# Cross-attention with an FP4 feed-forward: the order of turned weights and key pieces in two groups

### What does this kernel compute?

```python
def _L0_xattn_ref(q, k, v, wq, bq, wk, bk, wv, bv, wo, bo):
    qh, kh, vh = (proj(q, wq, bq), proj(k, wk, bk), proj(v, wv, bv))
    scores = jnp.einsum('bhqd,bhkd->bhqk', qh, kh) / jnp.sqrt(jnp.float32(D_K))
    probs = jax.nn.softmax(scores, axis=-1)
    ctx = jnp.einsum('bhqk,bhkd->bhqd', probs, vh)
    concat = ctx.transpose(0, 2, 1, 3).reshape(B, S, D_MODEL)
    return concat @ wo.T + bo
...
def _L0_ffn_ref(x, w_gate, w_up, w_down):
    gate = fp4_linear(x, w_gate)
    y = fp4_linear(x, w_up)
    h = jax.nn.silu(gate) * y
    return fp4_linear(h, w_down)
x = x + _L0_xattn_ref(_layernorm(x, axis=-1), ctx_1024, ctx_1024, ...)
x = x + _L0_ffn_ref(_layernorm(x, axis=-1), ...)
```

### Which lines change?

In groups 1 and 2 the second turned weight moves from second place to the end, behind both key pieces. The bookkeeping of what last used a bank follows: groups 2 and 3 start after a turned weight in every batch. Groups 0 and 3 keep their pieces, and in the last batch groups 1 and 2 have no key pieces.

```diff
     pieces = {0: [("K", 0), ("V", 0), ("K", 1), ("V", 1), ("V", 2), ("V", 3), ("V", 4), ("V", 5)],
-              1: [("T", 0), ("T", 1), ("K", 0), ("K", 1)],
-              2: [("T", 2), ("T", 3), ("K", 0), ("K", 1)],
+              1: [("T", 0), ("K", 0), ("K", 1), ("T", 1)],
+              2: [("T", 2), ("K", 0), ("K", 1), ("T", 3)],
               3: [("K", 0), ("K", 1)]}[g]
...
                     left[1 - before] = ((k_split, b * (2 * G) + 2 * AHEAD), (v_ready, b * NCH + NCH),
-                                        (wT_ready, b * W_BATCH + 2) if last else
-                                        (k_split, b * (2 * G) + (2 * (1 + AHEAD) + 2)),
-                                        (wT_ready, b * W_BATCH + 4) if last else
-                                        (k_split, b * (2 * G) + (2 * (2 + AHEAD) + 2)))[g]
+                                        (wT_ready, b * W_BATCH + 2), (wT_ready, b * W_BATCH + 4))[g]
```

### What did one profiled run look like?

One profiled execution on the slowest core, in us unless ns is written; L12 is line 12 of the kernel. 1 busy time (PEld: TensorE's weight loads), 2 busy tenths in 40 slices (PEclk: granted clock), 3 DMA queues, 4 the chain that ended last, 5 costly groups with the idle time before them and its releaser, 6 DMA issues. The chain is left out here.

```text
span 1147.2 us, 21074 instructions
## 1 busy us (share of the span) xinstructions
PE 1057.7 (92%) x7004; PEld 862.6 (75%) x7004; DVE 810.9 (71%) x1232; ACT 516.0 (45%) x964; POOL 533.6 (47%) x435
## 2 busy tenths in 40 slices
PE   5977999999999999999999998387999999999997
PEld 5876777678677787776777775266888888888885
DVE  6946687778787876877777776589666666666643
ACT  3432554554645645545556445354333333333321
POOL 4011755754656647547657456425343334333311
PEclk9988999999999999999999999699999999999998
DMA  8566265264453562543535517611111122211000
GB/s 281 182 185 172 49 174 142 79 167 111 115 162 96 169 163 76 159 119 93 163 97 146 153 36 261 216 42 47 55 56 59 61 67 69 67 63 55 28 19 27
DMA packets 93213, 128.48 MB, mean 112 GB/s; under 512 B 13680, under 2 KB 52976, under 8 KB 93168
## 3 DMA queue, kind: packets, MB, share of 16 engines
q1 hardware_dynamic: 93168, 127.90, 38.7%
HBM read 63.53 MB, written 27.23 MB: 79 GB/s over the span
## 5 line engine op out<-in xcount | busy, mean ns | idle before, releaser
L911 DVE TENSOR_REDUCE mx<-max_banks 112x1 f32<-112x752 f32 x256 | 236.1, 935 | 65.5 <-PE max_banks L1018 63.7
L857 ACT ACTIVATE probs<-score_bank 125x448 f32<-125x448 f32 x384 | 203.3, 542 | 85.9 <-PE score_bank L1039 81.1
L1018 PE MATMUL max_banks<-kstack,qstack 96*112 96x376 f32 x512 | 144.2, 363 | 14.7 <-DVE mx L911 11.4
L1039 PE MATMUL score_bank<-qstack,kstack 98*125 98x224 f32 x768 | 152.8, 287 | 2.7 <-DMA qstack<-mrow 1.5
L1039 PEld LDWEIGHTS score_bank<-qstack,kstack 98*125 98x125 f32 x768 | 131.3, 190 | 22.8 <-ACT probs L857 7.9
L95 PE MATMUL gu_banks<-w_hi,yT_hi 128*128 128x512 f32 (+1 forms) x336 | 126.0, 375 | 3.8 <-DVE raw_buf L1508 3.8
L97 PE MATMUL gu_banks<-w_hi,yT_lo 128*128 128x512 f32 (+1 forms) x336 | 124.7, 371 | 0.0
L1018 PEld LDWEIGHTS max_banks<-kstack,qstack 96*112 96x112 f32 x512 | 75.8, 178 | 63.1 <-issue 35.5
L768 POOL TENSOR_TENSOR half_sum<-probs 125x448 f32<-125x448 f32 x64 | 73.5, 1149 | 103.0 <-ACT probs L857 103.0
L1162 PE MATMUL side_bank<-probs,v_sb 125*32 125x224 f32 x1536 | 99.9, 366 | 10.1 <-ACT v_sb L881 10.1
L760 POOL TENSOR_TENSOR half_sum<-probs 125x672 f32<-125x672 f32 x32 | 57.4, 1793 | 97.5 <-ACT probs L857 97.5
(11 more groups left out here) (134 smaller groups left out, 2422.4 us busy)
## 6 DMA issues: line engine op xcount, KB each, us to landing
kstack<-kT_hi SPq DMA_DIRECT2D x256, 93.8 KB, 2.2
raw_buf<-ctxT SPq DMA_DIRECT2D x8, 1500.0 KB, 7.2
kstack<-kT_lo SPq DMA_DIRECT2D x128, 93.8 KB, 2.2
qstack<-q_s SPq DMA_DIRECT2D x96, 112.0 KB, 2.3
w_s<-w_T SPq DMA_DIRECT2D x33, 256.0 KB, 2.2
wt<-w_items SPq DMA_DIRECT2D x8, 1024.0 KB, 5.7
early_w<-w_s SPq DMA_DIRECT2D x4, 1024.0 KB, 8.1
late_lo<-w_s SPq DMA_DIRECT2D x5, 768.0 KB, 7.3
```

Of the source, the lines that this page charges most:

```text
L857: nc.scalar.activation(probs[:, h, 2 * cp * SQ:2 * (cp + 1) * SQ], score_banks[(HALF * h + cp) % 2][0:CH, 0:2 * SQ], ACT.Exp, scale=SCORE_ ...
L911: nc.vector.reduce_max(mx[:, 2 * h + t:2 * h + t + 1], max_banks[0:QT, t, :, 0:KH], AX.XY).then_inc(max_ready, 1)
L1018: last = nc.tensor.matmul(max_banks[0:QT, t, s, 0:KH], qstack[0:96, g, h, t * QT:(t + 1) * QT], kstack[0:96, g, h, k0:k0 + KH], start=True ...
L1039: last = nc.tensor.matmul(score_banks[(HALF * h + cp) % 2][0:CH, k * SQ:(k + 1) * SQ], kstack[0:STACK, g, h, c * CH:(c + 1) * CH], qstack[ ...
```

### What were the times without the change?

| what | value |
|---|---|
| median of 3 runs | 1148.36 us (1144.7 to 1148.79) |
| the profiled execution's own time | 1149.01 us |
| its span | 1147.2 us |
| PE busy | 1057.7 us (92%) |
| PEld busy | 862.6 us (75%) |
| DVE busy | 810.9 us (71%) |
| ACT busy | 516.0 us (45%) |
| POOL busy | 533.6 us (47%) |
| mean granted clock of TensorE | 0.976 |

### What did the forecast say?

The prediction took TensorE to bound the kernel in attention, busy through nearly all of a group. Its terms summed as 1148.4 + 13 + 2 + 4, about 1167 us, range 1155 to 1176.

### Faster or slower?

Change in run time: +3.6%.

The changed kernel takes 1188.69 us as a median (1187.63 to 1195.06), the one before 1148.57 us in the same runs: 1.0359 times as long, 95% interval 1.0335 to 1.0382. That is slower, as forecast, but by 40 us instead of 19.

The account below looks back on a forecast made before the run.

Parts of the forecast that it names:

- The wait of group 1: Group 1's products wait for VectorE's low half of the second key piece, starting 2.9 us later; net 1.8 us, times 7: 13 us.
- The old waits for the maxima: Behind group 1's products, two TensorE waits for VectorE's maxima, 0.91 and 0.17 us, should vanish as VectorE catches up.
- The wait of group 2: Group 2's products wait behind an exponential and two evictions after the last key product: 0.3 us, times 7: 2 us.
- The load ahead of the stored maxima: Next batch's weight load may delay the store of the maxima; group 3 waits 0 to 1.5 us: 4 us as a middle.
- a wait in its order is time added: In attention TensorE is busy through nearly all of a group, so each wait in its order adds to the time.
- The way to the other side: VectorE reaches the low half early, products hardly wait, 1.08 us of waits go per batch: about 1141 us; faster 0.04.

### Why the direction was right and the size was wrong

**The main cause.** The new order makes two waits of TensorE in each of the seven batches with key pieces. Ahead of group 1's products it waits 2.00 to 2.18 us, because VectorE frees their bank only behind the sums of head 2; ahead of group 3's scores it waits 1.26 to 2.06 us, because the store of the maxima that they need now stands close behind a load of 1 MB in the same queue (0.5 us behind it in batch 2, counted from 0, against 1.8 us before). In eight of the fourteen cases the granted clock then falls from 1.00 to 0.50. On balance the waiting grew by 21.5 us, and TensorE's busy time by 17.4 us with the same matmuls. With VectorE making the low half ahead of those sums, the load issued behind the store, and the new order kept, the kernel took 1147.15 us, 0.9981 times before (0.9968 to 0.9995), at a clock of 1.00 from 110 to 690 us, the stretch that holds all fourteen waits.

**The wait of group 1** was forecast from VectorE's order: the bank for the products now holds the second key piece, whose low half stands behind the sums of head 2. Right: the products were put 2.9 us later in the group, and they start 12.79 us after its first row (318.87 - 306.08) against 9.81 before (303.94 - 294.13), 2.98 later. That first row of the kernel before is:

```profile
294.13 0.60 PE L1018 MATMUL max_banks<-kstack,qstack 96*112 96x376 f32 x2
```

Of these 2.98 us, 2.15 are the wait for the low half, and 0.47 are a wait for the context, which the forecast did not have. With the low half made ahead of the sums, and nothing else altered in the changed kernel, the wait was about 0.40 us and the kernel took 1164.90 us.

**The old waits for the maxima** were said to vanish in exchange. They did: from 11.4 to 3.8 us in total. Group 1 was put at 13 us net; by its waits it is about 11 (seven times 2.15, and 3.4 for the context, less 7.6).

**The wait of group 2** was put at 0.3 us net a batch, and the wait is 0.40; less the 1.7 us saved ahead of the turned maxima it is about 1 us in all, against 2.

**The load ahead of the stored maxima** was put at 0 to 1.5 us a batch, 4 us as the middle (seven times the middle of that range would be 5). It cost 9.7 us, close to the upper end: this term was put at less than half of its size. With the load issued behind the store, and nothing else altered in the changed kernel, the waits went and the kernel took 1165.58 us.

**What failed** is the step from waits to time, "a wait in its order is time added". The forecast waits sum to 19 us and the measured ones to 21.5, but the time grew by 40. That the two sums of waits lie so close is in part luck: group 1 and group 2 were put 3 us too high, the load 6 us too low. The sum priced the matmuls behind each wait at the duration they had before, and left out that the engine can come back at half its clock: sixteen products took 1.72 us instead of 0.96, and the eight low stretches cost about 17 us (an estimate from the granted clock in stretches of 2 us). With group 1 back in its old order, or its low half made first, so that of the two waits only group 3's were left, the clock fell three times in that stretch, always in group 3; with the load moved, so that only group 1's were left, it fell four times, always behind those. With both waits removed and the new order kept it did not fall there. The clock thus follows the waits, not the order of the pieces. The Trainium skill, page "TensorE: Matmul & The Clock Gate", section "HAM oscillation — how this bites in real kernels", describes a kernel that falls back to the low clock again and again because of a wait in each turn of its loop. This trace shows the same pattern, though in eight of fourteen waits only. Which of equal waits brings it is not settled here: batch 3's 2.17 us in group 1 was followed by it and batch 4's 2.15 us was not, and in the kernel before a wait of about 1.26 us ahead of group 0's products stands in every batch without a fall of the clock behind it.

**The way to the other side** that was named, VectorE reaching the low half early, did not occur: the sums stood ahead of it. But it is close to what the kernel does that makes the low half first and issues the load behind the store, and that one took 1147.15 us, not 1141: against 7.3 us less of waits for the maxima it has 5.5 us for low halves and 3.6 us more for the context.

### What carries over to other kernels?

When a piece of work moves, ask which buffer its neighbours inherit and what stands ahead, in the releasing engine's own order, of the copy that frees it; then look at what else was issued from the same queue behind the moved piece. Where TensorE runs at full clock nearly without a gap, as here, look at the granted clock behind each repeated wait before pricing it at its length: here 21.5 us of waits brought 17.4 us of slower matmuls with them. A loss that looks like the price of an order may lie in one line of another engine's program: here two moves, one in VectorE's program and one in the program that issues the transfers, gave all of it back.

### What was not expected of the hardware?

The first sum of head 2 took VectorE 1.56 us beside running additions of GpSimd, and 0.65 us in the kernel with the low half first and the load behind the store, where GpSimd was at its last short addition; the second took 0.96 and 0.62. In the changed kernel GpSimd and VectorE at that place read:

```profile
315.16 1.16 POOL L772 TENSOR_TENSOR half_sum<-half_sum,probs 125x448 f32<-125x448 f32 x1
316.39 0.92 POOL L775 TENSOR_TENSOR half_sum<-half_sum 125x224 f32<-125x224 f32 x1
```

```profile
315.24 1.56 DVE L925 TENSOR_TENSOR half_sum<-probs 125x448 f32<-125x448 f32 x1
316.83 0.96 DVE L930 TENSOR_TENSOR half_sum<-half_sum,probs 125x448 f32<-125x448 f32 x1
```

Each of VectorE's sums starts while an addition of GpSimd is running and ends about 0.5 us after it (316.80 against 316.32, 317.79 against 317.31). So the sums, moved behind the low half, became cheap, and the waits for the maxima did not return. The Trainium skill, page "SBUF — State Buffer", section "Who interferes with whom", says that a VectorE instruction with two SBUF inputs contends with a GpSimd instruction that reads SBUF. These durations agree, but no run varied GpSimd's part alone, so the cause is argued and not shown; nor is it shown that the cheaper sums alone kept those waits away.

The low clock cost about 1.7 us behind seven of the eight waits and about 5.1 us behind the eighth (566 to 577 us in the changed kernel), with TensorE busy all through once the wait was over. What made that one longer was not tested.
